# First attention: corrections of two neighbouring units in one GpSimd chain, and the counts reordered in ScalarE's and GpSimd's steps

### Which function is being tuned?

```python
qr = apply_rope(q, cos, sin)
kr = apply_rope(k, cos, sin)
draft = jnp.einsum('bhqd,bhkd->bhqk', qr, kr)
draft = draft + jnp.where(causal_future, neg, jnp.asarray(0.0, dtype))
num_remain = max(min(Sq, MIN_REMAIN), Sq - int(Sq * MASK_OUT))      # 128
_, draft_indices = jax.lax.top_k(draft, num_remain)
...
scores = jnp.einsum('bhqd,bhkd->bhqk', qr, kr) / np.sqrt(HD).astype(np.float32) + mask
attn = jax.nn.softmax(scores, axis=-1)
out = jnp.einsum('bhqk,bhkd->bhqd', attn, v)
```

### Which lines change?

The four corrections per step on GpSimd become two. Each works on two neighbouring units at once (on one, where the other has qt 0): `move(3)` on the fourth count of unit u+3 with the third of unit u+4, `move(1)` on the second count of u+5 with the first of u+6. The first guess goes one unit further ahead (7 instead of 6), with scores, statistics (8) and exponentials (7). ScalarE's step begins with counts 3 and 2 and then has the exponentials; GpSimd's step is near chain, guess, far chain. The arithmetic is rewritten: signs and halves go into constants, and the first correction runs through the same ten operations as the others, with their rule that an error of at most 3.5 moves nothing.

```diff
-    AHEAD = 7
+    AHEAD = 8
...
-        count = m.sbuf("count", [P, SLOTS, 5, R0])
-        error = m.sbuf("error", [P, SLOTS, 2, R0])
-        tmp = m.sbuf("tmp", [P, SLOTS, 5, 4, R0])
+        count = m.sbuf("count", [P, SLOTS, R0])
+        exact = m.sbuf("exact", [P, R0])
+        surplus = m.sbuf("surplus", [P, SLOTS, R0])
+        error = m.sbuf("error", [P, 2, SLOTS, R0])
+        tmp = m.sbuf("tmp", [P, SLOTS, 4, R0])
+        turn_back = m.sbuf("turn_back", [P, SLOTS, R0])
+        square = m.sbuf("square", [P, SLOTS, R0])
+        by = m.sbuf("by", [P, SLOTS, R0])
...
-        moved = m.sems("moved", 5)
+        guessed = m.sem("guessed")
+        moved_near = m.sem("moved_near")
+        moved_far = m.sem("moved_far")
...
-                has(scores, 7)
+                has(scores, 8)
...
-                dve.wait_ge(moved[4], searched(ii, u) + 1)
+                dve.wait_ge(moved_near, ii * UNITS + u + 1)
...
-                has(statistics, 7)
+                has(statistics, 8)
...
+            for slot in range(SLOTS):
+                t.memset(surplus[:, slot, :], (slot % TT + 1) * P - 2 * TARGET).then_inc(consts_ready, 1)
...
-                var, dev, shift, sd = (tmp[:, slot, 0, x, :] for x in range(4))
-
+                var, dev, shift, sd = (tmp[:, slot, x, :] for x in range(4))
+
...
-                t.tensor_tensor(thr[:, slot, :], euler[:], sd, ALU.pow).then_inc(moved[0], 1)
-
-            def move(c):
+                t.tensor_tensor(thr[:, slot, :], euler[:], sd, ALU.pow).then_inc(guessed, 1)
+
+            def correct(step_unit, units, moved):
+
+                first, n = units[0] % SLOTS, len(units)
+                settle = chain()
+                new, old = (error[:, (step_unit + x) % 2, first:first + n, :] for x in range(2))
+                excess, turn, sq, move, rate, level = (
+                    x[:, first:first + n, :] for x in (surplus, turn_back, square, by, slope, thr))
+                settle(t.tensor_tensor(new, count[:, first:first + n, :], excess, ALU.subtract))
+                t.tensor_tensor(turn, new, old, ALU.mult)
+                settle(t.tensor_tensor(sq, new, new, ALU.mult))
+                t.tensor_scalar(turn, turn, 0.0, 0.5, ALU.is_ge, ALU.max)
+                settle(t.tensor_scalar(sq, sq, 4 * WITHIN * WITHIN, None, ALU.is_gt))
+                t.tensor_tensor(rate, rate, turn, ALU.mult)
+                settle(t.tensor_tensor(move, new, sq, ALU.mult))
+                settle(t.tensor_tensor(move, move, rate, ALU.mult))
+                settle(t.tensor_scalar(move, move, -0.5, 1.0, ALU.max, ALU.add))
+                t.tensor_tensor(level, level, move, ALU.mult).then_inc(moved, 1)
+
+            def move(c, moved):
 
 
                 def stage(ii, u):
-                    slot, qt = u % SLOTS, u % TT
-                    if qt == 0:
-                        return
-                    k = searched(ii, u)
-                    L = (qt + 1) * P
-                    wait_apart(pool, counted[c], k + 1, pool_passed)
-                    new, old = error[:, slot, c % 2, :], error[:, slot, (c + 1) % 2, :]
-                    settle = chain()
-                    by, turn, outside, grown = (tmp[:, slot, c + 1, x, :] for x in range(4))
-                    rate = slope[:, slot, :]
-                    settle(t.tensor_scalar(new, count[:, slot, c, :], -0.5, L / 2 - TARGET, ALU.mult, ALU.add))
-                    if c == 0:
-                        settle(t.tensor_tensor(by, new, rate, ALU.mult))
-                    else:
-
-                        t.tensor_tensor(turn, new, old, ALU.mult)
-                        settle(t.tensor_tensor(outside, new, new, ALU.mult))
-                        t.tensor_scalar(turn, turn, 0.0, 0.5, ALU.is_ge, ALU.max)
-                        settle(t.tensor_scalar(outside, outside, WITHIN * WITHIN, None, ALU.is_gt))
-                        t.tensor_tensor(rate, rate, turn, ALU.mult)
-                        settle(t.tensor_tensor(by, new, outside, ALU.mult))
-                        settle(t.tensor_tensor(by, by, rate, ALU.mult))
-                    settle(t.tensor_scalar(grown, by, -0.5, 1.0, ALU.max, ALU.add))
-                    t.tensor_tensor(thr[:, slot, :], thr[:, slot, :], grown, ALU.mult).then_inc(moved[c + 1], 1)
+                    units = [v for v in (u, u + 1) if v % TT]
+                    for v in units:
+                        wait_apart(pool, counted[c - (v - u)], searched(ii, v) + 1, pool_passed)
+                    correct(u + c, units, moved)
                 return stage
 
             def step(has):
-                has(first_guess, 6)
-                has(move(3), 3)
-                has(move(2), 4)
-                has(move(1), 5)
-                has(move(0), 6)
+                has(move(3, moved_near), 3)
+                has(first_guess, 7)
+                has(move(1, moved_far), 5)
 
             turns(pool, step)
 
...
 
             def count_scores(c):
                 def stage(ii, u):
-                    slot, qt = u % SLOTS, u % TT
+                    slot, qt, n = u % SLOTS, u % TT, ii * UNITS + u
                     if qt == 0:
                         return
                     L = (qt + 1) * P
-                    act.wait_ge(moved[c], searched(ii, u) + 1)
                     if c == 0:
-                        act.wait_ge(exped, after(ii * UNITS + u + 1))
+                        act.wait_ge(guessed, searched(ii, u) + 1)
+                        act.wait_ge(exped, after(n + 1))
+                    elif c == 3:
+                        act.wait_ge(moved_near, n)
+                    else:
+                        act.wait_ge(moved_far, n + c - 1)
                     for j in range(R0):
                         last = nc.scalar.activation(junk_act[:, c, j, 0:L], exps[slot][:, j, 0:L], ACT.Sign,
                                                     bias=thr[:, slot, j:j + 1], scale=-1.0,
-                                                    accum_out=count[:, slot, c, j:j + 1])
+                                                    accum_out=count[:, slot, j:j + 1])
                     last.then_inc(counted[c], 1)
                 return stage
 
...
                 nc.scalar.activation(o_all[:, i, qt, :], ps_o[:, 0:R0 * HD0], ACT.Copy).then_inc(scaled, 1)
 
             def step(has):
-                has(exponentials, 6)
+                has(count_scores(3), 3)
+                has(count_scores(2), 4)
+                has(exponentials, 7)
                 has(probs_out(0), 0)
                 has(probs_out(1), 0)
-                has(count_scores(3), 3)
+                has(count_scores(1), 5)
                 has(probs_out(2), 0)
-                has(count_scores(2), 4)
+                has(count_scores(0), 6)
                 has(probs_out(3), 0)
-                has(count_scores(1), 5)
-                has(count_scores(0), 6)
                 has(output, 0)
 
...
-        guess[row % P, row // P] = z / 2, 0.5 / ((row + 1) * density)
+        guess[row % P, row // P] = z / 2, -0.25 / ((row + 1) * density)
```

More of the change, by code:

```diff
@@ L619, in _ @@
             start_ahead(pe, *attended)
-            pe.wait_ge(consts_ready, 6)
+            pe.wait_ge(consts_ready, 6 + SLOTS)
             def scores(ii, u):
@@ L711, in below @@
                 wait_apart(dve, exped, after(n + 1), passed)
-                dve.wait_ge(moved[4], searched(ii, u) + 1)
+                dve.wait_ge(moved_near, ii * UNITS + u + 1)
                 for j in range(R0):
                     last = nc.vector.tensor_scalar(junk[:, j, 0:L], exps[slot][:, j, 0:L], thr[:, slot, j:j + 1], None,
-                                                   ALU.is_ge, ALU.add, accum_out=count[:, slot, 4, j:j + 1])
+                                                   ALU.is_ge, ALU.add, accum_out=exact[:, j:j + 1])
                 last.then_inc(step_done, 1)
@@ L729, in select @@
                 dve.wait_ge(step_done, 2)
-                nc.vector.tensor_scalar(missing[:], count[:, slot, 4, :], -1.0, float(KEEP), ALU.mult, ALU.add)\
+                nc.vector.tensor_scalar(missing[:], exact[:], -1.0, float(KEEP), ALU.mult, ALU.add)\
                     .then_inc(step_done, 1)
@@ L796, in step @@
                 has(select, 2)
-                has(statistics, 7)
-            dve.wait_ge(consts_ready, 6)
+                has(statistics, 8)
+            dve.wait_ge(consts_ready, 6 + SLOTS)
             turns(dve, step)
@@ L832, in first_guess @@
                 settle = chain()
-                var, dev, shift, sd = (tmp[:, slot, 0, x, :] for x in range(4))
+                var, dev, shift, sd = (tmp[:, slot, x, :] for x in range(4))
+                t.memset(error[:, (u + 1) % 2, slot, :], 0.0)
                 t.tensor_tensor(dev, st[:, :, 1], st[:, :, 4], ALU.subtract)
```

### Where does the old version spend its time?

How to read it: one execution, slowest core, us unless ns; L and a number is a source line. 1 busy time by engine, 2 the same in 40 slices (tenths; PEclk the granted TensorE clock), 3 DMA queues, 4 the chain that set the end, 5 groups by cost and what they waited for, 6 DMA issues and landing times. The chain is left out here.

```text
span 3982.9 us, 51920 instructions
## 1 busy us (share of the span) xinstructions
PE 3105.5 (78%) x14297; PEld 2406.0 (60%) x14329; DVE 2097.6 (53%) x5097; ACT 1866.9 (47%) x4928; POOL 1442.3 (36%) x4637
## 2 busy tenths in 40 slices
PE   7646664566666664666689999899999999999977
PEld 5435554555555553555444444588888888888843
DVE  3367777777777777777751111234344443434345
ACT  3488886788888885887020010232222323223211
POOL 1277776677777775776010000011010110101000
PEclk9855555555555555555599999999999999999978
DMA  6500000000000000000210000000000000000000
GB/s 174 162 20 17 17 15 11 17 17 17 17 17 16 10 17 16 17 9 1 87 53 0 0 0 0 32 16 27 11 16 26 11 16 26 11 16 11 0 28 26
DMA packets 84987, 99.59 MB, mean 25 GB/s; under 512 B 4932, under 2 KB 62664, under 8 KB 82144
## 3 DMA queue, kind: packets, MB, share of 16 engines
q1 hardware_dynamic: 84708, 97.11, 7.7%
HBM read 67.73 MB, written 29.36 MB: 24 GB/s over the span
## 5 line engine op out<-in xcount | busy, mean ns | idle before, releaser
L913 ACT ACTIVATE a_junk_act<-a_exps,a_thr 128x256 bf16<-128x256 f32 (+2 forms) x1536 | 923.5, 614 | 147.3 <-POOL a_thr L847 145.2
L667 PEld LDWEIGHTS a_ps_o<-v_all,a_pT 128*128 128x128 f32 x2560 | 575.7, 333 | 21.6 <-issue 17.8
L667 PE MATMUL a_ps_o<-v_all,a_pT 128*128 (+1 forms) x2560 | 570.2, 367 | 16.0 <-ACT a_pT L926 16.0
L1531 POOL TENSOR_TENSOR a_probs<-a_probs,a_rinv 128x1024 f32<-128x1024 f32 x64 | 121.4, 1897 | 1117.4 <-DVE a_rinv L1557 1117.4
L631 PE MATMUL a_ps_s<-a_kT,a_qT 64*128 64x384 f32 (+3 forms) x512 | 118.9, 562 | 503.7 <-ACT a_exps L899 489.9
L631 PEld LDWEIGHTS a_ps_s<-a_kT,a_qT 64*128 64x128 f32 x512 | 64.3, 309 | 553.9 <-ACT a_exps L899 532.2
L714 DVE TENSOR_SCALAR_CACHE_REDUCE a_junk<-a_exps,a_thr 128x384 uint8<-128x384 f32 (+2 forms) x384 | 211.9, 607 | 257.6 <-POOL a_thr L876 257.6
L1354 PE MATMUL a_ps_p<-a_xT_high,a_w_low 128*128 128x512 f32 (+1 forms) x768 | 316.8, 412 | 6.9 <-DVE a_w_low L1542 6.9
L651 PE MATMUL a_ps_t<-ident_sb,a_probs 128*128 128x128 f32 x1152 | 293.4, 428 | 28.0 <-DVEq L791 28.0
L899 ACT ACTIVATE a_exps<-a_ps_s,a_nmax 128x384 f32<-128x384 f32 (+3 forms) x512 | 234.9, 523 | 164.2 <-DVE a_stats L702 93.9
L913 ACT ACTIVATION_READ_ACCUMULATOR a_junk_act<-a_exps,a_thr 128x1 f32 x1536 | 307.4, 200 | 0.0
(11 more groups left out here) (216 smaller groups left out, 6568.8 us busy)
## 6 DMA issues: line engine op xcount, KB each, us to landing
qT_scratch<-p_turned SPq DMA_DIRECT2D x32, 512.0 KB, 3.5
a_qT<-qT_scratch SPq DMA_DIRECT2D x64, 256.0 KB, 2.7
a_loaded<-in_w1T SPq DMA_DIRECT2D x8, 1536.0 KB, 6.3
kT_scratch<-p_turned SPq DMA_DIRECT2D x16, 512.0 KB, 4.7
a_kT<-kT_scratch SPq DMA_DIRECT2D x32, 256.0 KB, 3.5
a_loaded<-in_wo1T SPq DMA_DIRECT2D x8, 1024.0 KB, 4.7
xT_all<-in_qw_gu SPq DMA_DIRECT2D x4, 1376.0 KB, 5.8
p_xT<-in_xT SPq DMA_DIRECT2D x16, 256.0 KB, 2.6
```

The source lines that it names most:

```text
L667: last = nc.tensor.matmul(ps_o[:, j * HD0:(j + 1) * HD0], pT[:, bank, j * P:(j + 1) * P], v_all[:, i, kb, :], start=(kb == 0 and j == 0), ...
L913: last = nc.scalar.activation(junk_act[:, c, j, 0:L], exps[slot][:, j, 0:L], ACT.Sign, bias=thr[:, slot, j:j + 1], scale=-1.0, accum_out=c ...
```

### How long did it take before?

| | before |
|---|---|
| time, median of 3 | 3977.92 us (3975.9 to 3978.37) |
| the profiled execution: its time, its span | 3984.76 us, 3982.9 us |
| 306 to 1692 us, in the first attention (1386 us): PE busy | 834.78 us |
| the same stretch: DVE busy | 1021.44 us |
| the same stretch: ACT busy | 1081.18 us |
| the same stretch: POOL busy | 1032.30 us |
| 300 to 1700 us: one correction on POOL, c = 1 to 3 | ten operations, means of 224 to 284 ns, 2.53 us in sum |
| the same: one first guess on POOL | thirteen operations, 5.16 us in sum, of which the two powers 1.06 and 1.08 us |
| the same: ACT's counts, 256, 384, 512 wide | 515, 614, 714 ns for one head, and a 200 ns read of the sum that partly overlaps the next |
| the same: ACT's exponentials, 128, 256, 384, 512 wide | 361, 467, 584, 682 ns for one head |
| the same: ACT's copy of a transposed chunk | 604 ns |

### What happened to the run time?

The kernel now needs 5.5% more time.

The changed kernel takes 4196.17 us (4195.79 to 4196.52) against 3978.14 us: a ratio of 1.0549, with a 95% interval of 1.0537 to 1.0562, or 218 us more. The forecast had the direction, but its range ended at 4135 us. The profiled execution of the changed kernel spans 4194.0 us. The whole difference lies in the first attention: between 300 and 1700 us the changed kernel copies 95 units' outputs where the kernel before copied 105, and its last output copy starts at 2118.9 us instead of 1906.9.

What follows compares the result with a forecast made beforehand. It took a new GpSimd loop of 53 us per four units, against 48 to 49 before, to bound the first attention: 4 us more, 32 times, 130 us, of which it took 95, giving 4073 us (3935 to 4135).

Steps and rivals of the forecast that it cites:

- GpSimd's loop: First attention: GpSimd's work and its waits for counts, 41 + 7 + 5 = 53 us per four units, against 48 to 49 before.
- ScalarE's work "the same": First attention: ScalarE's work was claimed unchanged, with its wait for the first guess (117 us from 300 to 1700) going.
- GpSimd sets the pace before.: First attention, kernel before: GpSimd sets the pace, a unit per 13.2 us, waiting only 55 of 1400 us for counts.
- The change removes 6 us of GpSimd work per four units.: GpSimd, first attention: 47 us of corrections and guesses per four units become 41 us.
- ScalarE's wait for the first guess goes.: ScalarE, first attention: its wait for the first guess, 117 us from 300 to 1700 us, should go.
- A new loop closes over count, near chain, guess and far chain, 130 us slower.: First attention: waits of 7 and 5 us on GpSimd make 4 us more per four units, 32 times.
- From 130 us to 95.: Discount on the loop's 130 us: 95 us taken, as such sums leave out slack that both orders have.
- The other side, 3870 us.: First attention: corrections near 2.6 us, guess near 4.5, loop some 47, ScalarE regains most of 117 us; faster 0.20.
- How the chains stretch.: GpSimd, first attention: a correction takes 2.6 us alone, 3.3 where VectorE gets in its way, say 2.95.

### Why was the prediction right in direction and wrong in size?

**The main cause of the 218 us** is the order of the stages: it makes two paths longer, and both have to be undone. On ScalarE the copy of a unit's output came to stand right behind the last copy of transposed rows and waits 2.7 us for TensorE's products in two of four units (176.5 us of idle time instead of 15.6). On GpSimd the far chain stands behind near chain and guess, while the near chain waits for a count that waits for the last step's far chain. With the output copy moved behind two counts the changed kernel was 120 us slower than the one before instead of 218, with the guess first in GpSimd's step 177, with both 12.

**The step that failed** is that GpSimd's loop was taken for the only path, with ScalarE's work "the same" and therefore harmless. The work was the same (1866.9 and 1866.3 us busy), but what stands between ScalarE's copies wasn't. In the steps of units 384 and 512 wide the changed kernel has nothing between the last copy and the output copy, where the kernel before has one of the counts 1 and 0. The prediction has no term for this wait. Moving the output copy behind two counts took 98 us off the changed kernel. With ScalarE's old order back, and all else as changed, the output copies waited 15.7 us and the kernel was 101 us slower than the one before. Had GpSimd's loop been the only path, moving the guess first would have given 166 us; it gave 41.

**GpSimd sets the pace before.** The prediction took this from GpSimd's short waits for counts, 55 us of 1400 in the kernel before. No run tested it by itself; it is a reading of the trace. In the changed kernel it no longer holds: there GpSimd waits 438 us for counts in the same stretch.

**The change removes 6 us of GpSimd work per four units.** Near enough: eight corrections of 2.95 us and three guesses of 5.6 are 40.4 us and not 41, so by its own prices the prediction should have had 6.5 us, 210 in all. GpSimd's busy time, which leaves out the gaps inside a chain, fell by 181 us (1442.3 to 1261.4). An operation on 128 x 8 numbers took 0.20 us like one on 128 x 4. None of it became time, since GpSimd's idle time for counts rose by more.

**ScalarE's wait for the first guess goes.** Right: 145.2 us of it before, none after. Waits for corrected thresholds took its place, 198.3 us.

**A new loop closes over count, near chain, guess and far chain, 130 us slower.** The mechanism was right and its size close. The prediction had GpSimd wait 2.0, 2.4 and 2.8 us for counts in the near chains of three steps and 4.8 us in the far chain of the step without a guess, 12 us per four units. GpSimd's waits for counts in one period of the changed kernel (in brackets; 904 to 962 us):

```profile
907.61 0.29 POOL L866 TENSOR_TENSOR a_error<-a_count,a_surplus 128x4 f32<-128x4 f32 x1 [2.55 <-ACT a_junk_act L923]
...
922.92 0.47 POOL L866 TENSOR_TENSOR a_error<-a_count,a_surplus 128x4 f32<-128x4 f32 x1 [2.36 <-ACT a_junk_act L923]
...
930.55 0.20 POOL L866 TENSOR_TENSOR a_error<-a_count,a_surplus 128x8 f32<-128x8 f32 x1 [4.46 <-ACT a_junk_act L923]
...
935.92 0.20 POOL L866 TENSOR_TENSOR a_error<-a_count,a_surplus 128x8 f32<-128x8 f32 x1 [2.79 <-ACT a_junk_act L923]
...
950.31 0.20 POOL L866 TENSOR_TENSOR a_error<-a_count,a_surplus 128x8 f32<-128x8 f32 x1 [3.63 <-ACT a_junk_act L923]
...
959.22 0.20 POOL L866 TENSOR_TENSOR a_error<-a_count,a_surplus 128x4 f32<-128x4 f32 x1 [1.34 <-ACT a_junk_act L923]
```

The four foreseen waits are 2.36, 2.79, 3.63 and 4.46 us, 13.2 in sum. Two more, 2.55 and 1.34 us, are not in the prediction. Each is for a count that ScalarE began right behind a wait of its own for TensorE: of 2.65 us before the output copy at 904.32, and of 3.53 us before the third copy of a unit 512 wide at 956.42. With the output copy behind two counts the kernel was 120 us slower than the one before; putting the guess first in GpSimd's step as well took off 108.6 us, so most of the 120 was the loop.

**From 130 us to 95.** The prediction took off 35 us because "such sums leave out slack". Wrong: no row supported the discount, and what the sum had left out was a wait that made the path longer. Without it the forecast would have been 4108 us, still 88 below the measured time.

**The other side, 3870 us.** The prediction's way to a faster kernel was that VectorE would get in GpSimd's way less. In the changed kernel a chain's ten operations have means of 218 to 297 ns, 2.63 us in sum, against 2.53 before; a guess's thirteen take 4.92 us and a new memset 0.10, against 5.16. In sum the interference did not go away.

**How the chains stretch.** A chain took 2.6 us alone (from 950.31 to 952.89 us in the changed kernel) and 3.6 where VectorE's operations on two inputs ran beside it (from 901.44 to 905.06). A part of the second, in the timeline of the changed kernel:

```profile
901.87 0.20 POOL L868 TENSOR_TENSOR a_square<-a_error 128x4 f32<-128x4 f32 x1
...
902.19 2.20 DVE L726 SCALAR_TENSOR_TENSOR a_probs<-a_exps,a_thr 128x384 f32<-128x384 f32 x4
902.40 0.50 POOL L870 TENSOR_SCALAR a_square<-a_square 128x4 f32<-128x4 f32 x1
902.99 0.40 POOL L871 TENSOR_TENSOR a_slope<-a_slope,a_turn_back 128x4 f32<-128x4 f32 x1
903.34 0.57 POOL L872 TENSOR_TENSOR a_by<-a_error,a_square 128x4 f32<-128x4 f32 x1
904.00 0.45 POOL L873 TENSOR_TENSOR a_by<-a_by,a_slope 128x4 f32<-128x4 f32 x1
```

GpSimd's last four operations here take 0.20 to 0.27 us in an undisturbed chain and 0.40 to 0.57 us here. VectorE's four take 0.55 us each, and if their 2.20 us are shared out evenly, each of GpSimd's four ends 0.06 to 0.16 us behind the end of one of them. The Trainium skill (SBUF — State Buffer, section "SBUF: two separate sides") says that GpSimd and a VectorE operation with two inputs in SBUF take one pair of ports in turn, each for its whole instruction; these times agree with it.

**What stays open.** Both edits leave the kernel 0.3% behind the one before, though GpSimd works 210 us less (1232.5 us busy). There ScalarE still waits 140 us before copies of transposed rows, against 78.6 before, up to 3.5 us for one, since the third of the four copies of a unit 512 wide still has no count in front of it; with ScalarE's old order back the longest such wait was 1.3 us. A count in this place together with a late output copy and the guess first wasn't tried, nor were TensorE's scores behind the products. Nor was a kernel with single chains in the new order, or one with the guess a unit less ahead, so what the pairs and the extra unit are worth by themselves isn't shown.

### What carries over to other kernels?

In a software pipeline each engine works off its stages in order, so a reorder can close a loop over several engines or leave a short consumer right behind its producer; follow every wait of every engine through one period, not only those of the engine that sets the pace. Four units' worth of steps, each with its own mix of stages, had to be followed here, because the harm sat in the steps where a stage that covers a wait is absent. Where two paths hold a kernel, shortening one shows only a part of what it costs (41 us for the guess first, 108.6 with the other path out of the way), so the edits are to be measured alone and together.

### What did the runs show of the hardware?

TensorE's small products are long enough to be waited for, and the prediction had no term for them. One 128-row chunk of the four heads, four products with 16 columns in fp32, is eight matmul records and takes 1.73 to 1.84 us, at a granted clock of 0.50, the 1.2 GHz level, throughout the first attention in both kernels. The output copy's wait of 2.66 us at 962.11 is what was left of two such chunks (3.43 us from 958.55 on) when ScalarE had made its last copy of transposed rows (until 959.46).
